# Routed mixture: four groups of row buffers instead of two, and the experts of eight tiles packed in two words

**Profiler page.** One profiled execution on the slowest core, in us unless ns is written; L12 is line 12 of the kernel. 1 busy time (PEld: TensorE's weight loads), 2 busy tenths in 40 slices (PEclk: granted clock), 3 DMA queues, 4 the chain that ended last, 5 costly groups with the idle time before them and its releaser, 6 DMA issues. The chain is left out here.

```text
span 4318.7 us, 112079 instructions
## 1 busy us (share of the span) xinstructions
PE 2805.3 (65%) x40296; PEld 2273.8 (53%) x40297; DVE 2191.9 (51%) x5835; ACT 1075.1 (25%) x2551; POOL 1292.1 (30%) x1389
## 2 busy tenths in 40 slices
PE   4455666166665665665544556664896787887698
PEld 4444555155555555555434445553675566665576
DVE  4332333375665665665443333334774565666476
ACT  2122333122222222222022223331102333333100
POOL 2345555211111111111024355551101444444100
PEclk8668999565665665565566689995896777878699
DMA  6215665300000000000042155663000000000001
GB/s 203 75 61 121 99 100 97 97 3 4 3 3 4 3 3 3 3 3 3 3 158 75 55 125 99 100 101 107 0 0 21 1 0 0 0 0 0 20 0 39
DMA packets 178055, 193.61 MB, mean 45 GB/s; under 512 B 20202, under 2 KB 169082, under 8 KB 177698
## 3 DMA queue, kind: packets, MB, share of 16 engines
q0 software_dynamic: 53760, 75.53, 10.2%
q1 hardware_dynamic: 123938, 112.90, 8.7%
HBM read 86.36 MB, written 102.01 MB: 44 GB/s over the span
## 5 line engine op out<-in xcount | busy, mean ns | idle before, releaser
L393 POOL DMA_INDIRECT routed_sum<-s_ffn_staged x288 | 448.0, 1555 | 373.5 <-ACT s_ffn_staged L464 364.5
L599 DVE SCALAR_TENSOR_TENSOR s_ffn_hidden<-s_ffn_bank,s_ffn_staged,s_ffn_silu 128x128 f32<-128x128 f32 x288 | 101.0, 351 | 540.6 <-ACT s_ffn_silu L451 540.6
L383 POOL DMA_INDIRECT routed_rows<-s_ffn_rowbuf,s_ffn_index x256 | 246.5, 963 | 372.8 <-DVE s_ffn_index L526 295.4
L1774 POOL TENSOR_TENSOR s_attn_S_decayed<-s_attn_S,s_attn_chunk_decay 128x128 f32<-128x128 f32 x128 | 64.1, 501 | 892.7 <-DVE s_attn_S L2110 892.7
L631 PE MATMUL s_ffn_bank<-s_ffn_gu_hi,s_ffn_xT_hi 128*128 x576 | 192.3, 334 | 172.1 <-DVE s_ffn_xT_lo L587 168.8
L898 DVE SCALAR_TENSOR_TENSOR x<-s_ffn_y_ps,s_ffn_combine,x 128x256 f32 (+1 forms) x512 | 247.7, 484 | 110.7 <-PE s_ffn_y_ps L939 71.3
L631 PEld LDWEIGHTS s_ffn_bank<-s_ffn_gu_hi,s_ffn_xT_hi 128*128 128x128 f32 x576 | 109.8, 191 | 229.0 <-issue 229.0
L939 PE MATMUL s_ffn_y_ps<-s_ffn_w_hi,s_ffn_xT_hi 128*128 128x512 f32 x512 | 217.0, 424 | 1.4 <-DVE s_ffn_xT_lo L879 1.4
L939 PE MATMUL s_ffn_y_ps<-s_ffn_w_lo,s_ffn_xT_hi 128*128 128x512 f32 x512 | 204.3, 399 | 0.0
L939 PE MATMUL s_ffn_y_ps<-s_ffn_w_hi,s_ffn_xT_lo 128*128 128x512 f32 x512 | 204.0, 398 | 0.0
L638 PE MATMUL s_ffn_bank<-ident,s_ffn_rowbuf 128*128 128x128 f32 x128 | 32.1, 345 | 233.8 <-DVE s_ffn_rowbuf L489 233.5
(11 more groups left out here) (416 smaller groups left out, 8511.9 us busy)
## 6 DMA issues: line engine op xcount, KB each, us to landing
s_ffn_staged<-routed_rows SPq DMA_DIRECT2D x288, 144.0 KB, 2.5
routed_sum<-s_ffn_blank SPq DMA_DIRECT2D x4, 4224.0 KB, 22.1
s_ffn_gu_hi<-routed_sum SPq DMA_DIRECT2D x8, 1024.0 KB, 11.2
s_ffn_gu_lo<-routed_sum SPq DMA_DIRECT2D x8, 1024.0 KB, 11.9
routed_rows<-s_ffn_pad SPq DMA_DIRECT2D x34, 144.0 KB, 1.8
routed_sum<-s_ffn_staged POOLq DMA_INDIRECT x288, 3.8
x<-in_L_attn_x_dram SPq DMA_DIRECT2D x8, 512.0 KB, 7.8
s_ffn_staged<-n_L_ffn_expert_gate_dram SPq DMA_DIRECT2D x16, 256.0 KB, 4.3
```

The lines of the kernel that those rows point to most:

```text
L383: nc.gpsimd.indirect_dma_start(rows_dram, bass.IndirectOffsetOnAxis(index[:, n, t, k:k + 1], 0), rowbuf[:, at + t, :], None).then_inc(scat ...
L393: nc.gpsimd.indirect_dma_start(accs[n % ACCS], bass.IndirectOffsetOnAxis(token, 0), y[:, n % YR, :], None, compute_op=ALU.add).then_inc(ad ...
L599: nc.vector.scalar_tensor_tensor(hidden[:, b, 0:I], gu_ps[b][:, I:2 * I], xg[:, u, bass.ds(e + D, 1)], silu[:, b, 0:I], ALU.mult, ALU.mult ...
```

**Old kernel.**

| | us |
|---|---|
| median of 3 runs | 4316.97 (4316.59 to 4324.17) |
| profiled execution, its time | 4320.53 |
| its span in the trace | 4318.7 |
| TensorE busy | 2805.3 (65%) |
| VectorE busy | 2191.9 (51%) |
| GpSimd busy | 1292.1 (30%) |
| ScalarE busy | 1075.1 (25%) |
| one scatter of rows (L383) on GpSimd, mean of 256 | 0.963 |

**Computes.**

```python
def _L0_ffn_ref(hidden_states, gate_w, expert_gate, expert_up, expert_down, shared_gate, shared_up, shared_down):
    TOP_K = 4
    x = hidden_states.reshape(-1, H)                      # 4096 tokens of 256
    scores = jax.nn.sigmoid(x @ gate_w.T)                 # 16 experts
    topk_w, topk_idx = jax.lax.top_k(scores, TOP_K)
    topk_w = topk_w / (topk_w.sum(-1, keepdims=True) + 1e-20)
    combine = jnp.zeros((T, E), x.dtype).at[jnp.arange(T)[:, None], topk_idx].add(topk_w)
    g = jax.nn.silu(jnp.einsum('th,ehi->tei', x, expert_gate))
    u = jnp.einsum('th,ehi->tei', x, expert_up)
    expert_out = jnp.einsum('tei,eih->teh', g * u, expert_down)
    y = jnp.einsum('te,teh->th', combine, expert_out)
    sg = jax.nn.silu(x @ shared_gate)
    shared_out = sg * (x @ shared_up) @ shared_down
    return (y + shared_out).reshape(B, S, H)
...
x = x + 0.5 * _L0_ffn_ref(_layernorm(x), ...)             # the change acts here
x = x + _L0_attn_ref(_layernorm(x), ...)
x = x + 0.5 * _L0_ffn_ref(_layernorm(x), ...)             # and here
x = x + 0.5 * _L1_ffn_ref(_layernorm(x), ...)
x = x + _L1_attn_ref(_layernorm(x), ...)
x = x + 0.5 * _L1_ffn_ref(_layernorm(x), ...)
```

**Patch.** The row buffers hold four groups, with four scatter semaphores, and normalising waits for the scatter of the group four before. The weight splits happen at tiles 6, 12, 18 and 24 in place of 3, 9, 15 and 21. The two expert tables (column and number) are replaced by one table of two words for each eight tiles, which a product of the expert numbers with a constant matrix of powers of 16 makes; six digits of four bits stand in a word, the first two of the first word being the last two tiles of the eight before. TensorE and VectorE load both words at the start of each loop body and take each expert out by a shift and a mask, and by a multiplication for the column.

```diff
--- before.py
+++ after.py
@@ -218,7 +218,7 @@
     REGION, ROW, ID = tiles * P + P, 288, D + E
     NT = tiles * TOP + E
     HALVES = (NT + P - 1) // P
-    RING, YR, ACCS = 8, 4, 2
+    RING, YR, ACCS, LEAD = 8, 4, 2, 4
     W = 2 * I
     NW = KC * UNIT * W
     a = g.args
@@ -237,7 +237,7 @@
         earlier, ones = st.sb("earlier", [P, P]), st.sb("ones", [P, P])
         base, tile_no, pad = st.sb("base", [P, E]), st.sb("tile_no", [P, HALVES]), st.sb("pad", [P, ROW])
         blank = st.sb("blank", [P, D])
-        rowbuf = st.sb("rowbuf", [P, 2 * GT, ROW])
+        rowbuf = st.sb("rowbuf", [P, LEAD * GT, ROW])
         score = st.sb("score", [P, 2, GT, E])
         before = st.sb("before", [P, GT + 1, E])
         combine, total = st.sb("combine", [P, GT, E]), st.sb("total", [P, GT])
@@ -251,9 +251,9 @@
         past = st.sb("past", [P, HALVES, E])
         skipped = st.sb("skipped", [P, HALVES, E])
         expert, first, real = (st.sb(n, [P, HALVES]) for n in ("expert", "first", "real"))
-        plan = st.sb("plan", [P, HALVES, 3])
-        expert_of = st.sb("expert_of", [1, NT], I32)
-        col_of = st.sb("col_of", [1, NT], I32)
+        plan = st.sb("plan", [P, HALVES, 2])
+        digits = st.sb("digits", [P, HALVES, 2 * NT // RING])
+        packed = st.sb("packed", [1, 2 * NT // RING], I32)
         row_of = st.sb("row_of", [1, NT], I32)
         xg = staged[:, 0, 0:RING * ROW].rearrange("p (r c) -> p r c", c=ROW)
         y = staged[:, 1, 0:YR * D].rearrange("p (r c) -> p r c", c=D)
@@ -268,7 +268,7 @@
         w_hi, w_lo, ready = sem("w_hi"), sem("w_lo"), sem("ready")
         scored, chain_sem, counted, ranked, routed = (sem(n) for n in ("scored", "chain", "counted", "ranked", "routed"))
         numbered, planned, tabled, picked = sem("numbered"), sem("planned"), sem("tabled"), sem("picked")
-        scattered = [sem(f"scattered{b}") for b in range(2)]
+        scattered = [sem(f"scattered{b}") for b in range(LEAD)]
         cleared, padded = sem("cleared"), sem("padded")
         xn_done, xT_done, xhi_done, xlo_done = (sem(n) for n in ("xn_done", "xT_done", "xhi_done", "xlo_done"))
         logits_done, gu_done, silu_done, h_done = (sem(n) for n in ("logits_done", "gu_done", "silu_done", "h_done"))
@@ -285,7 +285,7 @@
         mv, rstd, rstd_done, ln_vector, ln_gpsimd = layernorm_stats(g, st, x, tiles, sem, arrived)
         chain = chained(chain_sem)
         chosen, mask_vector = top_k_mask(g, st, GT, E, TOP, chain)
-        N_CONSTS = 5
+        N_CONSTS = 6
 
         s_gu = staged[:, 0, 0:KC * 2 * D].rearrange("p (k n) -> p k n", k=KC)
         s_dn = staged[:, 0, KC * 2 * D:KC * 3 * D].rearrange("p (k n) -> p k n", k=KC)
@@ -298,7 +298,14 @@
         def unit_of(gu, dn, u):
             return gu[:, :, u * UNIT * W:(u + 1) * UNIT * W], dn[:, u * UNIT * D:(u + 1) * UNIT * D]
 
-        SPLIT_AT = {3 + 6 * u: u for u in range(E // UNIT)}
+        SPLIT_AT = {6 + 6 * u: u for u in range(E // UNIT)}
+
+        def expert_at(words, v):
+
+            return (words[0] >> 4 * (v + 2) if v < 4 else words[1] >> 4 * (v - 4)) & 15
+
+        def load_words(eng, i):
+            return [eng.value_load(packed[0:1, bass.ds(2 * i + h, 1)], min_val=0, max_val=16 ** 6 - 1) for h in range(2)]
         back = [(gu_hi[:].bitcast(F32), gu_lo[:].bitcast(F32))[n].rearrange("p k (t d) -> p (k t) d", d=D)
                 for n in range(ACCS)]
         block = ctx.enter_context(nc.Block())
@@ -310,7 +317,8 @@
                 sp.dma_start(s_gu[:, :, at:at + D], a[f"L0_ffn_shared_{n}"].rearrange("(k p) i -> p k i", p=P)
                              ).then_inc(shared_loaded, 16)
             sp.dma_start(s_dn, a["L0_ffn_shared_down"].rearrange("(j p) n -> p j n", p=P)).then_inc(shared_loaded, 16)
-            for v, n in ((earlier, "earlier"), (ones, "ones"), (base, "slot_base"), (tile_no, "tile_no"), (pad, "pad")):
+            for v, n in ((earlier, "earlier"), (ones, "ones"), (base, "slot_base"), (tile_no, "tile_no"), (pad, "pad"),
+                         (digits, "digits")):
                 sp.dma_start(v[:], g.consts[n]).then_inc(consts_loaded, 16)
 
             def unit_loads(u):
@@ -343,8 +351,8 @@
                 sp.dma_start(rows_dram[bass.ds(at, P), :], pad[:]).then_inc(padded, 16)
             sp.wait_ge(tabled, 3)
             sp.wait_ge(padded, 16 * (E + 1))
-            for b in range(2):
-                sp.wait_ge(scattered[b], 16 * TOP * GT * groups // 2)
+            for landed in scattered:
+                sp.wait_ge(landed, 16 * TOP * GT * groups // LEAD)
             sp.wait_ge(cleared, 16 * ACCS)
             sp.wait_ge(w_lo, 1 + E // UNIT)
 
@@ -371,7 +379,7 @@
             ln_gpsimd(pool)
 
             for n in range(groups):
-                at = n % 2 * GT
+                at = n % LEAD * GT
                 pool.wait_ge(numbered, 2 + n)
                 pool.wait_ge(xn_done, (n + 1) * GT)
                 nc.gpsimd.iota(rowbuf[:, at:at + GT, ID].bitcast(I32), [[P, GT]], base=n * GT * P,
@@ -381,7 +389,7 @@
                 for t in range(GT):
                     for k in range(TOP):
                         nc.gpsimd.indirect_dma_start(rows_dram, bass.IndirectOffsetOnAxis(index[:, n, t, k:k + 1], 0),
-                                                     rowbuf[:, at + t, :], None).then_inc(scattered[n % 2], 16)
+                                                     rowbuf[:, at + t, :], None).then_inc(scattered[n % LEAD], 16)
 
             for n in range(NT):
                 pool.wait_ge(ey_done, n + 1)
@@ -484,9 +492,9 @@
             dve.wait_ge(rstd_done, 1)
 
             def normalise(t):
-                if t >= 2 * GT and t % GT == 0:
-                    dve.wait_ge(scattered[t // GT % 2], 16 * TOP * GT * (t // GT // 2))
-                nc.vector.tensor_scalar(rowbuf[:, t % (2 * GT), 0:D], x[:, t, :], mv[:, t, 0:1], rstd[:, t:t + 1],
+                if t >= LEAD * GT and t % GT == 0:
+                    dve.wait_ge(scattered[t // GT % LEAD], 16 * TOP * GT * (t // GT // LEAD))
+                nc.vector.tensor_scalar(rowbuf[:, t % (LEAD * GT), 0:D], x[:, t, :], mv[:, t, 0:1], rstd[:, t:t + 1],
                                         ALU.subtract, ALU.mult).then_inc(xn_done, 1)
 
             def x_low(t):
@@ -573,13 +581,11 @@
             chain(dve, nc.vector.tensor_scalar(real[:], expert[:], E - 0.5, float(P), ALU.is_lt, ALU.mult))
             chain(dve, nc.vector.tensor_tensor(first[:], first[:], real[:], ALU.mult))
             nc.vector.scalar_tensor_tensor(plan[:, :, 1], expert[:], float(REGION), first[:], ALU.mult, ALU.add)
-            nc.vector.tensor_scalar(plan[:, :, 0], expert[:], E - 1.0, float(W), ALU.min, ALU.mult)
-            nc.vector.tensor_scalar(plan[:, :, 2], expert[:], E - 1.0, None, ALU.min).then_inc(planned, 1)
+            nc.vector.tensor_scalar(plan[:, :, 0], expert[:], E - 1.0, None, ALU.min).then_inc(planned, 1)
 
             dve.wait_ge(tabled, 1)
-            nc.vector.tensor_copy(col_of[:], logit_ps[0:1, 0:NT])
-            nc.vector.tensor_copy(row_of[:], logit_ps[0:1, NT:2 * NT])
-            nc.vector.tensor_copy(expert_of[0:1, :], logit_ps[0:1, 2 * NT:3 * NT]).then_inc(tabled, 2)
+            nc.vector.tensor_copy(row_of[:], logit_ps[0:1, 0:NT])
+            nc.vector.tensor_copy(packed[:], logit_ps[0:1, NT:NT + 2 * NT // RING]).then_inc(tabled, 2)
 
             def ex_low(n, b):
                 dve.wait_ge(exhi_done, n + 1)
@@ -591,9 +597,9 @@
             ex_low(1, 1)
 
             def body(i, first, last):
+                words = load_words(dve, i)
                 for u in range(RING):
-                    n, b = i * RING + u, u % 2
-                    e = dve.value_load(expert_of[0:1, bass.ds(n, 1)], min_val=0, max_val=E - 1)
+                    n, b, e = i * RING + u, u % 2, expert_at(words, u)
                     dve.wait_ge(esilu_done, n + 1)
                     at_least(dve, ehT_done, n - 1)
                     nc.vector.scalar_tensor_tensor(hidden[:, b, 0:I], gu_ps[b][:, I:2 * I], xg[:, u, bass.ds(e + D, 1)],
@@ -636,7 +642,7 @@
                 at_least(pe, xlo_done, t - 1)
                 for k in range(KC):
                     mm = nc.tensor.transpose(xT_ps[t % 2][:, k * P:(k + 1) * P],
-                                             rowbuf[:, t % (2 * GT), k * P:(k + 1) * P], g.ident[:])
+                                             rowbuf[:, t % (LEAD * GT), k * P:(k + 1) * P], g.ident[:])
                 mm.then_inc(xT_done, 1)
 
             transpose_x(0)
@@ -685,11 +691,12 @@
                     mm.then_inc(ranked, 1)
 
             pe.wait_ge(planned, 1)
-            for r in range(3):
-                for h in range(HALVES):
-                    at, n = r * NT + h * P, min(P, NT - h * P)
-                    mm = nc.tensor.matmul(logit_ps[0:1, at:at + n], plan[:, h, r:r + 1], g.ident[:, 0:n], start=True,
-                                          stop=True)
+            for h in range(HALVES):
```

(24 more changed lines are left out.)

**After the run.** The edit saved 6.8% of the run time.

The changed kernel took 4027.32 us (median of 4, 4018.82 to 4030.42) against 4320.35 us (4316.59 to 4324.17) for the kernel before, run with it: a ratio of 0.9319, 95% interval 0.93 to 0.9337, that is 293 us less. The profiled execution spans 4028.6 us where it was 4318.7.

A forecast was written before the change was run, and what follows sets the result against it. The prediction took scatter-landing waits to bound routing and a chain of latencies the expert loop. Gains of 172 us (routing) and 24 us (loops) sum to 196, so 4317 - 196 = 4121 us; predicted 4120, between 4065 and 4190.

The forecast's parts named there:

- 172 us from the two routing passes: Routing passes: four row buffers end VectorE's waits for scatter landings, 86 us gained in each mixture, 172 in both.
- 24 us from the two loops over expert tiles: Expert loops: fewer table loads return 56 us at most, less 26 for word loads and a few for arithmetic; sign uncertain.
- the price of a table load on TensorE: Expert loop: two table loads from SBUF on TensorE's queue together explain 0.22 us a tile, 2.69 against 2.47.
- a deduction of 18 us from each routing pass: Routing: not all 104.8 us of waits are gained, 86 us a mixture remain, for TensorE's ready work and exposed weight splits.
- 12 us a mixture: Routing: after each stall TensorE has work ready, about 2 us each time, 12 in all, taken off the gain.
- 6 us for weight splits: Routing: all four weight splits now come outside a stall, so two ScalarE copies of 3 us show.
- a chain of latencies: Expert loop: first product, silu, hidden, low half and next first product follow one another and set a tile's time.
- Its floor: Expert loop: 2.47 us from product to product in the peeled part with constant table addresses, against 2.69 in the loop.
- 0.1 us a tile for two word loads in eight tiles: Expert loop: two word loads of roughly 0.4 us each per eight tiles give back 0.1 us a tile, 26 us.
- The rival that the forecast feared: Expert tiles: register arithmetic emitted anew per product operand; 0.6 us on each of 288 tiles eats 172 us; slower: 0.03.

**Why the direction was right and the size wrong.**

The forecast was 4120 us, between 4065 and 4190, by 172 us from the two routing passes and 24 us from the two loops over expert tiles; measured were 4027.32 us, below the range. By the two traces the routing passes gave 217.6 us, the loops 87.8, and the attention stage took back 15.4: the two misses of 46 and 64 us, less 15, are the 94 us that the sum was short. The step that failed most is the price of a table load on TensorE, taken as 0.11 us and measured as 0.66; the second is a deduction of 18 us from each routing pass that did not show.

**The main cause of the gain was named rightly.** VectorE stood 207.5 us in 12 waits for scatters to land before it could write into one of two groups of row buffers, and the forecast built the larger part of its gain on them. With four groups and the moved weight splits, and nothing else changed, the kernel took 4094.32 us in place of 4324.58 (ratio 0.9461, interval 0.9435 to 0.9486): 230 of the 293 us. The waits in the first routing pass of before show the chain: VectorE for the landing, TensorE for VectorE, and GpSimd, whose landing all wait for, for the next index. A line gives the waiting engine, what released it, and the us in all, the times and the longest us.

```profile
POOL routed_rows L383 <- DVE s_ffn_index L526: 149.5, 7, 24.7
DVE s_ffn_rowbuf L489 <- DMA routed_rows<-s_ffn_rowbuf,s_ffn_index: 104.8, 6, 18.3
...
PE s_ffn_bank L638 <- DVE s_ffn_rowbuf L489: 93.0, 6, 16.9
```

With four groups, in the same pass of the changed kernel:

```profile
POOL routed_rows L391 <- issue: 31.7, 104, 0.3
...
POOL routed_rows L391 <- DVE s_ffn_index L534: 29.7, 6, 20.4
```

GpSimd and VectorE had worked in turns and now work side by side; GpSimd is within some 10 us of its own limit (114.65 us busy and 31.7 us of gaps of 0.3 us in a pass of 157; of the 29.7 us of waits 20.4 lie ahead of its first scatter). The Trainium skill says, in "Perfetto Trace Analysis", section "Optimization Strategy", that the same gap repeating on an engine can mean that there are too few buffers for the next tile; here the gap was 17 us, twelve times, and doubling the buffers removed all twelve.

**The deductions from it failed.** The forecast took off 12 us a mixture because TensorE would have work ready after a stall, and 6 us for weight splits that would no longer hide in one. Neither shows in the sum. In the first mixture all 104.8 us of stalls were saved, 6.6 more over seven periods, which fell from 23.1 us without their stalls to 22.2, and 4.3 for a first index that came at 56.2 in place of 60.5 us, less 1.6 at the end: 114 us. A term that the forecast did not have is the clock. In each of the six stalls the granted clock fell to the level of 1.2 GHz, and TensorE came back at that level, as in the 5 us behind the first stall (the third number from the end is the granted clock):

```profile
83.90:88.90 5.00, 5.00 (x18) 4.42 (x19) 1.80 (x6) 0.76 (x2) 0.00 (x0) 0.50 0.00 0
```

Over the pass the granted clock rose from 0.66 to 0.79, and the same matmuls were busy 17 us less. By the Trainium skill, "TensorE: Matmul & The Clock Gate", section "What's actually happening", "the default state is throttled, and activity releases the throttle"; this trace agrees, with 0.50 behind the stall. That the clock gave the 6.6 us is likely from these numbers, but no run has it alone. The place of the splits was worth nothing: with them at the old tiles the changed kernel took 4026.43 us against 4027.32. What the splits cost now that no stall hides them was not measured; it is within the 22.2 us of a period.

**The loop was read as the wrong kind of chain.** The forecast took it for a chain of latencies: gate and up product on TensorE, silu on ScalarE, hidden and the low half of the next input on VectorE, next product. Its floor was 2.47 us a tile, read from the first eight tiles, which stand outside the hardware loop, and the 0.22 us above that in the loop were put down to the two table loads. The profile names the low half as what released the next product:

```profile
700.87 0.41 DVE L587 TENSOR_TENSOR s_ffn_xT_lo<-s_ffn_bank,s_ffn_xT_hi 128x256 fp32r<-128x256 f32 x1
...
701.65 0.38 PE L631 MATMUL s_ffn_bank<-s_ffn_gu_hi,s_ffn_xT_hi 128*128 x1 [0.56 <-DVE s_ffn_xT_lo L587]
```

But that is only the event that came last. The code has VectorE make the low half of tile n + 2 behind the hidden product of tile n, so the one at 700.87 us belongs to the first product of the tile after this one, at 704.36 us, and had been ready for 3 us by then. TensorE waited for nobody: a tile's own work on it is twelve matmuls at 0.11 us, 1.3 us, and two register loads. Loads taken away one by one show it: 2.69 us a tile with two, 2.03 with one, 1.37 with none. So a load costs 0.66 us, not the 0.11 of the forecast, and the 2.47 us were no floor, as the tiles outside the loop have two loads as well. In the trace's records of the queue the load itself takes 0.30 us; the register steps and the range check that `value_load` puts behind it hold the queue for the rest. With TensorE's two table loads a tile put back in the changed kernel, and VectorE still taking the expert from the words, the kernel took 4095.35 us, the same as with the buffers alone (4094.32): VectorE's load, in idle time, was free, and the gain of the words lies in TensorE's queue.

**What the words give back was put too low.** The forecast had 0.1 us a tile for two word loads in eight tiles. Two word loads and the rest of the start of a loop body, which holds eight tiles, leave a gap of 1.9 us on TensorE in eight tiles, 0.24 us a tile; before, the same place had a mean gap of 1.07 us where the other tiles had 0.57. One load a tile, with the register kept for the down product, is faster than the words (4009.27 us, ratio 0.9253, against 4027.32, ratio 0.9319). The rival that the forecast feared, register arithmetic emitted anew for each operand, costs nothing that shows: 12 x 0.11 us of matmuls nearly fill the 1.37 us of a tile.

**Not foreseen: a loss elsewhere.** The faster loops gave 87.8 us, but the words together only about 67 (4094.32 with the buffers alone, 4027.32 with both). The attention stage behind the first loop took 1401.8 us in place of 1386.4 with the same instructions, and a part of the second routing pass's gain is missing too: it reached its first hidden product after 241.5 us, and after 230.8 in the kernel with the buffers alone. The cause of both losses is open.

**Still open:** what holds the changed loop at 19.8 us per eight tiles. Four sums in place of two shortened 144 tiles only from 349.5 to 340.7 us. The trace of the changed kernel points at the ring of eight fetch slots, together with the body's start; in 300 us of the loop:

```profile
PE s_ffn_bank L706 <- DMA s_ffn_staged<-routed_rows: 41.8, 50, 2.5
PE s_ffn_bank L637 <- issue: 29.4, 15, 2.1
...
SPq L364 <- DMA routed_sum<-s_ffn_staged: 144.2, 119, 3.3
```

TensorE waits 50 times for the rows of a tile, and the queue that fetches them waits before nearly every fetch for a sum to land. For the seventh tile of each eight the times, averaged over the first mixture's loop, close to a ring: the fetch is issued 4.9 us after the sum of the tile eight before was, TensorE transposes the rows 2.2 us later, and this tile's own sum is issued 12.7 us after that, 19.8 us in all. Before the change TensorE had no wait for rows in 300 us of the loop. This is read from one trace; no run changed the number of slots or the body's start alone.

**What to carry to other kernels.**

Where two engines take turns in the trace, with one landing wait as long as the other's work, count the buffers first. The gain can exceed the sum of the waits: here it was 114 us for 104.8 in the first mixture, with a granted clock of 0.79 in place of 0.66. The releaser that a profile names is the last one in time; before a loop is called a chain of latencies, look up in the code which turn of that semaphore the instruction needs, and then count what stands in the engine's own queue, register loads included. Keep a loaded register for its second use before packing a table: here one table load a tile on TensorE beat its packed words.

**What the hardware showed unexpectedly.**

- A register load from SBUF, with the steps behind it, holds TensorE's queue for about 0.66 us, six matmuls of 0.11 us; two in a tile of 2.69 us were half of the loop's time, and the busy share doesn't show them.
- The changed loop runs at a lower clock than the slower one. The granted clock is 1.00 in the loop of before and 0.99 with one load a tile, but 0.90 in the changed loop, where it falls once in nearly every eight tiles, mostly at or just behind the gap of 1.9 us at a body's start. The windows of the changed kernel just ahead of such a gap, from its end on, and after that (the third number from the end is the granted clock):

```profile
434.00:439.70 5.70, 3.52 (x26) 2.79 (x24) 2.57 (x9) 2.94 (x10) 3.37 (x3) 1.00 0.75 127
439.70:443.60 3.90, 3.88 (x21) 3.89 (x22) 0.88 (x3) 1.46 (x6) 2.34 (x2) 0.61 0.74 122
444.00:447.00 3.00, 2.54 (x22) 2.32 (x21) 1.71 (x6) 2.26 (x8) 1.94 (x2) 1.00 0.58 96
```

  At 0.61, mostly the level of 1.2 GHz, a matmul of the expert tiles follows the last after 0.21 us and not 0.11.
- Behind a denser expert loop the next stage was longer. The three kernels whose loop takes 22.4 us per eight tiles have the attention stage at 1386.2 to 1386.4 us; the five with a loop of about 19 to 20 us have it at 1390.7, 1393.7, 1393.7, 1401.8 and 1403.6, one profiled execution each. The packed words as such don't do it: with the words on VectorE alone and the slow loop the stage took 1386.2 us. Most of the loss comes early. The same VectorE instruction starts 140.2 us into the stage before and 149.3 us after:

```profile
936.78 0.17 DVE L2087 TENSOR_TENSOR s_attn_terms<-s_attn_A_inst,s_attn_T_inst 128x8 f32<-128x8 f32 x1
```

```profile
788.48 0.17 DVE L2092 TENSOR_TENSOR s_attn_terms<-s_attn_A_inst,s_attn_T_inst 128x8 f32<-128x8 f32 x1
```

  The two part in the stretch from 80 to 100 us into the stage, before and after:

```profile
876.60:896.60 20.00, 14.34 (x273) 13.56 (x265) 14.17 (x41) 4.65 (x7) 0.00 (x0) 0.64 0.01 2
```

```profile
719.20:739.20 20.00, 11.54 (x256) 10.84 (x249) 11.01 (x35) 3.09 (x4) 0.00 (x0) 0.54 0.01 2
```

  The granted clock is 0.54 there where it was 0.64, but over the whole stage it is 0.61 in both, and TensorE is busy 823 us in both. So a lower clock throughout is not the cause; why the stage loses time was not shown.
